# A graph layer on one core: gathers without a pace, zeros after the destination loads, joins earlier, and GpSimd taking over node work at steps 120 and 104

## What was changed

- GpSimd's gathers no longer wait for the count of batches done.
- SyncE starts the zero stores only when the destination loads have landed.
- The work on the source keys (parts, transposes, high part) moves from before the counting to within its first batches; list work starts at batch 8 instead of 3, and joins at 46 instead of 42. ScalarE's counting loop is written out.
- The join of a group stands two columns of scatters behind it (`JOIN_AT` 2) instead of eight.
- `eaT` gets memory that the counting doesn't use, so that the first inputs are transposed before the count table is; the sum of candidates goes to bank 6; waits for `digits_ready` move to those who need them.
- GpSimd's products `xsc` start at step 120 instead of 128 (`MIX_ALONE`), and its outputs at step 104 (`END_ALONE`); ScalarE's share drops from three tiles to one there, VectorE's from one to none. The node loops are split to fit.

```diff
     JOIN_STEP = 5
-    JOIN_AT = 8
+    JOIN_AT = 2
     ROWS = FULL_P // 32 * 32
...
     CS = 4
-    LISTS_AT, TURN_AT, JOINS_AT, OPS = 3, 36, 42, 2
+    KEYS_AT, KEYS_TURN_AT, LISTS_AT, TURN_AT, JOINS_AT, OPS = 1, 3, 8, 40, 46, 2
     CHUNK_BITS = 2
...
     SPLIT = BLOCKS - 4
-    ALONE = 128
-    assert ALONE % (SPB * XR) == 0 and ALONE <= SPLIT * SPB
+    MIX_ALONE, END_ALONE = 120, 104
+    assert MIX_ALONE <= SPLIT * SPB and END_ALONE <= SPLIT * SPB
...
         highq = sb("highq", [P, ER, 2 * W], f16)
+        eaT = sb("eaT", [ED, 2, W])
         stepping = early.enter_context(ExitStack())
...
         weights = sb("weights", [P, 2, TB, D])
-        eaT = sb("eaT", [ED, 2, W])
         he = sb("he", [P, 2, W])
...
-        def run_nodes(eng, step, tail, begin=0):
+        def run_nodes(eng, step, tail, alone_too=True):
...
             unroll = SPB * XR
-            rounds, alone = STEPS // unroll, ALONE // unroll
+            rounds = STEPS // unroll
+            first = min(MIX_ALONE + 6, END_ALONE + 16) // unroll
+            then = -(-max(MIX_ALONE + 7, END_ALONE + 20) // unroll)
...
-            if begin == 0 and alone > 3:
+            if alone_too:
                 written(0, 3 * unroll)
-                looped(3, alone)
-                written(ALONE, ALONE + 2 * unroll)
-            else:
-                written(begin, ALONE + 2 * unroll)
-            looped(alone + 2, rounds)
+                looped(3, first)
+            written(first * unroll, then * unroll)
+            looped(then, rounds)
             written(rounds * unroll, STEPS + tail)
...
-        def solo(m):
-
-            return m < ALONE if isinstance(m, int) else m.below(ALONE)
-
         def live(n, total):
...
             return not isinstance(n, int) or 0 <= n < total
+
+        def below(m, limit):
+
+            return m < limit if isinstance(m, int) else m.below(limit)
+
+        def mixed_alone(m):
+
+            return below(m, MIX_ALONE)
+
+        def ended_alone(m):
+
+            return below(m, END_ALONE)
...
             sp.wait_ge(zero_set, 1)
+            sp.wait_ge(dst_in, DST_DMAS * 16)
...
-            COUNT_LEAD = 16
-
             def gather(t):
                 b, j = t // TB, t % TB
-                if j == 0 and b < XS:
-                    need(pool, counted, min(BATCHES, t - COUNT_LEAD))
                 if j == 0 and b >= XS:
...
                 m, s = n - 6, (u - 6) % 4
-                if live(m, STEPS) and not solo(m):
+                if live(m, STEPS) and not mixed_alone(m):
                     _, xsl, _, h = place(m, u - 6)
...
                 for m, w in scaled_steps(n, u, 18, 15):
-                    if solo(m):
+                    if ended_alone(m):
                         continue
-                    if isinstance(m, int) and m == ALONE:
-                        pool.wait_ge(fin_ready, ALONE)
+                    if isinstance(m, int) and m == END_ALONE:
+                        pool.wait_ge(fin_ready, END_ALONE)
                     v, B, o, h = w % ZR, m // SPB, (w // SPB) % OR, (w % SPB) * TB
...
-            run_nodes(pool, node_step, 15, ALONE)
+            run_nodes(pool, node_step, 15, alone_too=False)
...
             act.activation(iota_h[:, :], iota_i[:, :], ACT.Copy).then_inc(iota_set, 1)
-            act.wait_ge(src_parts, 1)
-            act.activation(src_key[:, :], src_key_i[:, :], ACT.Copy).then_inc(src_cols, 1)
-            act.activation(src_top[:, :], src_top_i[:, :], ACT.Copy).then_inc(src_cols, 1)
-            act.wait_ge(high_turned, 1)
-            act.activation(high_b[:, :], ps[2][0:BATCHES, :], ACT.Copy).then_inc(high_ready, 1)
-
-            act.wait_ge(dst_in, DST_DMAS * 16)
-            act.activation(dst_f[:, :, :], dst_x[:, :, :], ACT.Copy).then_inc(dst_set, 1)
             act.wait_ge(dst_cols, 1)
...
-            def count_step(b, u):
-                s = u % CS
+            def count_step(b):
+                s = b % CS
                 need(act, counted, b - CS + 1)
...
                     act.activation(steps[:, s, j, :], iota_h[:, 0:LOW], ACT.Sign,
-                                   bias=dst_step[:, bass.ds(at(b * TB + j), 1)]).then_inc(steps_ready, 1)
-
-            run(act, BATCHES, CS, count_step)
+                                   bias=dst_step[:, b * TB + j:b * TB + j + 1]).then_inc(steps_ready, 1)
+
+            for b in range(BATCHES):
+                count_step(b)
+                if b == KEYS_AT:
+                    act.wait_ge(src_parts, 1)
+                    act.activation(src_key[:, :], src_key_i[:, :], ACT.Copy).then_inc(src_cols, 1)
+                    act.activation(src_top[:, :], src_top_i[:, :], ACT.Copy).then_inc(src_cols, 1)
+                if b == KEYS_AT + 2:
+                    act.activation(dst_f[:, :, :], dst_x[:, :, :], ACT.Copy).then_inc(dst_set, 1)
+                if b == KEYS_AT + 3:
+                    act.wait_ge(high_turned, 1)
+                    act.activation(high_b[:, :], ps[2][0:BATCHES, :], ACT.Copy).then_inc(high_ready, 1)
...
                     need(act, m_done, b - 1)
+                    if b == 0:
+                        act.wait_ge(digits_ready, 1)
                     act.activation(he[:, b % 2, :], ps[3][:, :], ACT.Relu, bias=b1e_c[:, 0:1]).then_inc(h_ready, 1)
...
                     v, B, o, h = w % ZR, m // SPB, (w // SPB) % OR, (w % SPB) * TB
-                    share = 3 if solo(m) else 1 if not isinstance(B, int) or B < SPLIT else 2 if B < BLOCKS - 2 else 1 if B < BLOCKS - 1 else 2 if m < STEPS - 1 else 0
+                    share = 3 if ended_alone(m) else 1 if not isinstance(B, int) or B < SPLIT else 2 if B < BLOCKS - 2 else 1 if B < BLOCKS - 1 else 2 if m < STEPS - 1 else 0
                     act.wait_ge(offset_ready, at(B + 1))
...
             dve.tensor_scalar(dst_step[:, :], lo_i[:, :], -1.0, 0.5, ALU.mult, ALU.add).then_inc(dst_cols, 1)
-            dve.wait_ge(src_first, 48)
-            dve.wait_ge(src_rest, 16 * (G - 1))
-            dve.tensor_scalar(src_key_i[:, :], src_x[:, :], KEYS - 1, None, ALU.bitwise_and)
-            dve.tensor_scalar(src_top_i[:, :], src_x[:, :], 7 + CHUNK_BITS, None, ALU.arith_shift_right).then_inc(src_parts, 1)
-
             dve.wait_ge(iota_set, 1)
...
-            dve.wait_ge(src_cols, 2)
-            dve.wait_ge(consts, 11)
-            dve.wait_ge(dst_set, 1)
             here, before, after = dst_f[:, :, 1:TG + 1], dst_f[:, :, 0:TG], dst_f[:, :, 2:TG + 2]
...
+                dve.wait_ge(src_cols, 2)
+                dve.wait_ge(consts, 11)
+                dve.wait_ge(dst_set, 1)
                 dve.tensor_copy(gidx_g, gidx_i[:, :, :])
...
                         pass
+                if b == KEYS_AT:
+                    dve.wait_ge(src_first, 48)
+                    dve.wait_ge(src_rest, 16 * (G - 1))
+                    dve.tensor_scalar(src_key_i[:, :], src_x[:, :], KEYS - 1, None, ALU.bitwise_and)
+                    dve.tensor_scalar(src_top_i[:, :], src_x[:, :], 7 + CHUNK_BITS, None, ALU.arith_shift_right
+                                      ).then_inc(src_parts, 1)
                 count_step(b)
...
             dve.wait_ge(cand_summed, 1)
-            dve.tensor_scalar(cand_len_i[:, :], ps[2][:, 0:CANDS], 0.25, None, ALU.add)
-            link(dve.tensor_tensor(cand_new[:, :], cand_new[:, :], ps[2][:, 0:CANDS], ALU.mult))
+            dve.tensor_scalar(cand_len_i[:, :], ps[6][:, 0:CANDS], 0.25, None, ALU.add)
+            link(dve.tensor_tensor(cand_new[:, :], cand_new[:, :], ps[6][:, 0:CANDS], ALU.mult))
             link(dve.tensor_scalar(cand_low_i[:, :], cand_len_i[:, :], 65536 - DIGIT, None, ALU.bitwise_and))
...
                 m, v = n - 7, (u - 7) % ZR
-                if live(m, STEPS) and solo(m):
+                if live(m, STEPS) and mixed_alone(m):
                     _, xsl, _, h = place(m, u - 7)
...
                     last.then_inc(z_ready, 1)
-                if live(m, STEPS) and not solo(m):
-                    dve.wait_ge(xsc_ready, at(m + 1 - ALONE))
+                if live(m, STEPS) and not mixed_alone(m):
+                    dve.wait_ge(xsc_ready, at(m + 1 - MIX_ALONE))
                     dve.wait_ge(q_ready, at(m + 1))
...
                 m, v = n - 18, (u - 18) % ZR
-                if live(m, STEPS) and solo(m):
+                if live(m, STEPS) and ended_alone(m):
                     B, o, h = m // SPB, (v // SPB) % OR, (v % SPB) * TB
...
         def _(pe):
-            pe.wait_ge(ident_s, 1)
-            pe.wait_ge(src_cols, 1)
-            for j in range(TB):
-                last = pe.transpose(ps[2][0:BATCHES, j * P:(j + 1) * P],
-                                    src_key[:, :].rearrange("p (b j) -> p j b", j=TB)[:, j, :], ident[:, :])
-            last.then_inc(high_turned, 1)
-
             def count_step(b):
...
+            def turn_keys():
+                pe.wait_ge(ident_s, 1)
+                pe.wait_ge(src_cols, 1)
+                for j in range(TB):
```

(24 more changed lines are left out.)

## What the kernel has to compute

```python
# x: (100000, 128), 50000 edges sorted by dst, edge_attr: (50000, 64), all float32
deg = maximum(zeros(n).at[dst].add(1.0), 1.0)
edge_weight = (deg[src] * deg[dst]) ** (-0.5)
edge_msg = relu(edge_attr @ W1e + b1e) @ W2e + b2e
messages = (x[src] + edge_msg) * edge_weight[:, None]
agg = segment_sum(messages, dst, num_segments=n)
combined = (1.0 + gin_eps) * x + agg
h = relu(combined @ W1n + b1n) @ W2n + b2n
out = h + x
out = out * rsqrt(mean(out * out, axis=-1) + RMS_EPS) * rms_w
return layernorm(x + out)
```

## Baseline

| | before |
|---|---|
| median of 3 runs | 1326.11 us |
| profiled execution, span | 1321.8 us |
| TensorE busy | 1172.7 us (89%) |
| VectorE busy | 1238.7 us (94%) |
| ScalarE busy | 1073.4 us (81%) |
| GpSimd busy | 987.5 us (75%) |
| DMA | 328.20 MB, mean 248 GB/s |

### Its profile

The page is one execution under the profiler, slowest core; times in us unless marked ns, Lnnn a source line. Parts: engine busy times, 40 slices in busy tenths (PEclk is TensorE's granted clock), DMA queues, the critical chain, the costliest instruction groups (busy, mean ns, idle before and its releaser), DMA issues. The chain is left out here.

```text
span 1321.8 us, 31110 instructions
## 1 busy us (share of the span) xinstructions
PE 1172.7 (89%) x7595; PEld 840.8 (64%) x7595; DVE 1238.7 (94%) x4845; ACT 1073.4 (81%) x3759; POOL 987.5 (75%) x1281
## 2 busy tenths in 40 slices
PE   3798989999999999997798888888888888899992
PEld 2364557777777777775676666666666666677871
DVE  5999969999999999999399999899999999899997
ACT  4687936666666666665589999999999999999996
POOL 7587777777777777677777777777777722599996
PEclk9999989999999999999899999999999999999996
DMA  4999975655555555785776888878876765677754
GB/s 119 396 364 385 387 253 149 181 165 171 174 180 170 169 173 180 238 297 178 265 256 240 314 298 320 304 286 305 321 291 241 283 237 192 228 279 275 275 209 185
DMA packets 87158, 328.20 MB, mean 248 GB/s; under 512 B 24657, under 2 KB 27456, under 8 KB 62556
## 3 DMA queue, kind: packets, MB, share of 16 engines
q1 hardware_dynamic: 55832, 256.51, 51.8%
q0 software_dynamic: 29904, 69.48, 17.8%
q10 hardware_dynamic: 1268, 0.54, 0.2%
HBM read 180.14 MB, written 153.95 MB: 253 GB/s over the span
## 5 line engine op out<-in xcount | busy, mean ns | idle before, releaser
L695 POOL DMA_INDIRECT xs<-in_x,src_x x392 | 402.6, 1027 | 129.6 <-issue 116.4
L721 POOL DMA_INDIRECT agg_scratch<-staged,sca_i x385 | 380.7, 989 | 121.9 <-issue 114.2
L908 ACT ACTIVATE squares<-res 128x128 f32<-128x128 f32 x784 | 295.8, 633 | 0.2 <-DVE res L1325 0.2
L1548 PE MATMUL bank<-cT,w1n 128*128 128x512 f32 x392 | 214.4, 629 | 67.5 <-ACT cT L890 67.5
L908 ACT ACTIVATION_READ_ACCUMULATOR squares<-res 128x1 f32 x784 | 267.9, 526 | 0.0
L919 ACT ACTIVATE on<-z,offset,rstd 128x128 f32<-128x128 f32 x462 | 261.6, 859 | 0.4 <-DVE offset L1291 0.4
L1525 PEld LDWEIGHTS bank<-w2n,hn 128*128 128x128 f32 x1568 | 205.8, 191 | 70.3 <-issue 64.4
L1525 PE MATMUL bank<-w2n,hn 128*128 128x128 f32 x1568 | 206.7, 275 | 0.4 <-ACT hn L895 0.4
L895 ACT ACTIVATE hn<-bank,b1n_c 128x512 f32<-128x512 f32 x196 | 196.6, 1003 | 3.1 <-PE bank L1548 3.1
L890 ACT ACTIVATE cT<-bank 128x512 f32<-128x512 f32 x196 | 177.6, 906 | 13.1 <-PE bank L1541 13.1
L1462 PE MATMUL bank<-digits,picks 128*128 128x221 f16 x1568 | 185.3, 260 | 0.0
(11 more groups left out here) (186 smaller groups left out, 2299.6 us busy)
## 6 DMA issues: line engine op xcount, KB each, us to landing
agg_scratch<-zeros SPq DMA_DIRECT2D x48, 1024.0 KB, 5.9
xn<-in_x SPq DMA_DIRECT2D x48, 1024.0 KB
out<-on SPq DMA_DIRECT2D x48, 1024.0 KB, 4.5
ag<-agg_scratch SPq DMA_DIRECT2D x47, 1024.0 KB, 7.4
sums_scratch<-sums SPq DMA_DIRECT2D x49, 512.0 KB
staged<-sums_scratch POOLq DMA_DIRECT2D x28, 896.0 KB
highq<-src_key_scratch SPq DMA_DIRECT2D x49, 256.0 KB, 3.6
ea<-in_edge_attr SPq DMA_DIRECT2D x42, 256.0 KB
```

The lines of the kernel that those rows point to most:

```text
L695: pool.indirect_dma_start(out=xs[:, b % XS, j, :], out_offset=None, in_=x, in_offset=bass.IndirectOffsetOnAxis(ap=src_x[:, t:t + 1], axis= ...
L721: pool.indirect_dma_start(out=agg_rows, out_offset=bass.IndirectOffsetOnAxis(ap=sca_i[:, t:t + 1], axis=0), in_=staged[:, k % STAGES, j, : ...
L908: last = act.activation(squares[:, j, :], res[:, s, j, :], ACT.Square, accum_out=ssq[:, v // SPB, s * TB + j:s * TB + j + 1])
L1548: pe.matmul(ps[2 + s][:, :], w1n[:, :], cT[:, s, :], start=True, stop=True).then_inc(hn_done, 1)
```

## Timing with the edit

New time over old: 0.9889, so faster.

The changed kernel took 1309.68 us (median of 4 runs, 1309.16 to 1311.76), the kernel before 1325.76 us beside it (1324.74 to 1326.93): 16.1 us less, a ratio of 0.9889 (95% interval 0.9873 to 0.9904). Spans of the profiled executions: 1307.4 us after, 1321.8 us before.

What follows compares the result with a forecast made beforehand. Bounds: ScalarE up to step 128 and GpSimd's transfers; after the change, GpSimd's release. Release 1075, gathers 10 us earlier, joins 15 us later: 1080, last z 1293, 7 us earlier; 9 taken for possible larger gather gain: 1317 us, range 1304 to 1328.

Steps and rivals of the forecast that it cites:

- the last message would come 6 to 9 us earlier: Start of the kernel: earlier counting and the earlier transpose should be worth 6 to 9 us to the edge stage.
- the node stage would start 14 us earlier: Start of node stage: the edge-stage gain plus 7.7 us from a join six scatters earlier, some 14 us, not all kept.
- GpSimd's release sets the end: Node stage: outputs from step 104 precede product 120 in GpSimd's order, so the last z comes at release + 213 us.
- The freed gathers are 10 us earlier: GpSimd's gathers: they waited 6.5 us for counting after 55 us, perhaps as much before; estimated 10 us earlier.
- Six joins wait 2.5 us each, 15 us: Six joins: landing of 5.16 us less 2.6 us of scatters between leaves 2.5 us at each, 15 us.
- 52 steps of 2.77 us, last z at 1300: Node stage: product 143 at 1155.74, last z at 1300.0, 52 steps on; this pace was used for 75 steps.
- the release of 1080: GpSimd's release: unchanged 1075, gathers 10 us earlier, joins 15 us later, giving 1080 and the last z at 1293.

## Afterwards

### Why the prediction was right

The time is inside the range and the direction is right; 9 us were forecast and 16.1 measured.

**What made the kernel faster: everything ahead of the node stage.** With the earlier stages changed and the hand-over left at step 128 the kernel took 1306.35 us, 17.5 less than the 1323.89 before. Undone one at a time in that version, the parts cost by the medians: zero stores ahead of the destination loads 5.8 us, joins eight columns behind 4.4 us, first inputs transposed late 3.5 us, source keys ahead of the counting 2.5 us; together 16.2 of 17.5. The single values are not exact: the intervals of the last three ratios overlap with that of the version itself, 2.6 of the 4.4 us lie after the last z, and in the profiled execution with the zero stores ahead, the fastest of its four, the last z came only 1.7 us later. The later start of the list work and the written-out counting loop were not undone alone. Counting began at 10.31 instead of 20.98 us, the last message came at 606.2 instead of 621.3, and the first cT at 616.4 instead of 636.8. The prediction had this start right in kind and low in size: it said that the last message would come 6 to 9 us earlier, and it came 15.1 us earlier, and that the node stage would start 14 us earlier, and it started 20.4 us earlier. What it left out was the destinations' landing: with no zeros in the DMA queues VectorE began on them at 8.24 instead of 15.51 us, and with the zero stores put back ahead of them at 15.43 us.

**"GpSimd's release sets the end": right.** GpSimd's release is the moment when its last join has landed. The prediction said that outputs of step 104 ahead of product 120 would make z wait until then. It waited 14.8 us, and 6.6 to 16.0 us in five other kernels with this hand-over. Whenever the release moved, the last z followed: z of step 120 stood at 1071.2, 1072.9, 1077.2, 1077.6, 1083.3 and 1085.1 us in six kernels, and the last z 218.5 to 221.0 us later in each. With the hand-over moved as well the kernel was about 3 us slower than without it (1309.68 and 1306.35 us; the intervals of the ratios overlap, the last z came 2.9 us later): from z of step 120 on it saved 10.7 us by relieving ScalarE, and z of step 120 waited 14.8. That is one of two reasons why only 11.9 of the 20.4 us by which the node stage started earlier were left at the last z. The other 5.6 us were already lost with the hand-over at 128, where ScalarE, which before was busy without a gap from 700 to 1050 us, stood idle for 4.1 us; what held it was not found. On the kernel before, whose node stage starts late, the same hand-over gained 3.6 us. The same edit gains or loses depending on what is already waiting for GpSimd.

**"The freed gathers are 10 us earlier": right size, but the freed wait was not needed for it.** They ended 11.3 us earlier (523.6 us), and with the wait for the counting put back in the changed kernel they ended at 522.0 us, no later. The pace follows the counting, and the counting had moved: the wait that had cost 12.8 us before cost 1.5. Whether freeing the gathers would have done as much under the late counting was not run.

**"Six joins wait 2.5 us each, 15 us": the mis-sized term.** The prediction let each of the six inner joins wait 2.5 us for the scatters before it. They waited in three places, 9.2 us together, and the last join waited 2.08 us where 5.16 had been counted. The scatters thus ended 1.3 us earlier and not 5 later, and the release came at 1070.6 instead of 1080. The 5.8 us too many for the inner joins and the 3.1 us too many for the last one are most of the 9 us by which the release was misjudged. The Trainium skill, in Perfetto Trace Analysis, section DMA Instruction — SWDGE (GPSIMD), says that the profiler's end of such an instruction is the end of writing its descriptors, and not of moving the data. This trace agrees: a scatter is shown as 0.98 us, and a join behind it waited up to 5.27 us more for it to land.

**"52 steps of 2.77 us, last z at 1300": a misread row.** The prediction took the pace behind the hand-over from a row on z that seemed to end at 1300.0 us. The stretch asked of the trace ended at 1300 us, and the last z before stood at 1307.7; the pace is 2.92 us. Release to last z is therefore 225 us and not 213 (1070.6 to 1295.8). With the right pace the release of 1080 would have forecast 1304 for the last z, some 3 us earlier than before instead of 7. Two errors of opposite sign, 9 us too late for the release and 12 us too short for the rest, brought the forecast inside its range; the mechanism held, the sum was in part luck.

**The last 2 to 3 us** are behind the last z: from there to the end of the span it took 14.1 us before and 11.6 after. The prediction left this stretch unchanged. It is shorter in all kernels whose inner joins stand two columns behind and in no other; why, no experiment explains.

**A version that beats both.** Since z waited for the release, the hand-over has to stand where GpSimd is free, and the release has to be early. With only the first join two columns behind, the other inner joins eight behind, products from step 124 and outputs from 108, no z waits for GpSimd and the kernel takes 1296.11 us, ratio 0.9793 (0.9767 to 0.9818), against 1307.12 us with the same joins and the hand-over at 120 and 104; with 128 and 112 it is 1297.09 us.

### What to carry to other kernels

When work is handed to an engine that is still busy with something else, place the hand-over by the time at which that engine is free, and place it again after every change that moves either side: here the same edit gained 3.6 us on one version and cost about 3 on another; with all but the first join moved back, placing it four steps later took the kernel from 1307.12 to 1296.11 us. Before removing a wait, ask what sets the pace that it follows; the gathers' wait for the counting fell from 12.8 to 1.5 us when the counting began earlier, with the wait still in place. And when a row gives the last start of an instruction, check that its count is the whole count: a cut stretch looks like an early end.

### What the runs showed of the hardware

The time for which the last join stood idle behind the last scatter was not a constant: it was 5.16, 2.08, 7.88, 2.57, 6.89, 3.22, 5.73 and 2.66 us in eight of these kernels and 2.08 to 2.90 us in the six others. The join itself kept GpSimd waiting for 1.94 to 2.13 us in six kernels where the outputs stood right behind it, and for 7.93 us in one. Forecasts of the release are no better than that, a few us.

From the start of the last z to the end of the span it took 11.4 to 11.6 us in the seven kernels whose inner joins all stand two columns behind, and 13.9 to 14.1 us in the seven others, the kernel before among them. In two kernels of each kind, which were compared, the instructions there are the same and the last group of stores began 6.6 to 6.8 us after the last z. What differs behind it is open; it was not tried.

The same seven kernels with all inner joins two columns behind are those in which ScalarE could lose time in the node stage: from 700 to 1050 us it stood idle for 2.1 to 4.4 us in six of them and never in the seventh, nor in any of the seven others. In the changed kernel the idle time lay from 880 to 970 us, and the joins had waited for their scatters for 5.27 us up to 838.7 us, 3.02 us up to 917.1 us and 0.87 us up to 993.4 us. A link between the two is not shown.
